# A graph network on one core: the edge MLP's second layer by unit, places within a tile moved from the sort to the first neighbour sum, and fewer register checks

**Trace summary.** The page is one execution under the profiler, slowest core; times in us unless marked ns, Lnnn a source line. Parts: engine busy times, 40 slices in busy tenths (PEclk is TensorE's granted clock), DMA queues, the critical chain, the costliest instruction groups (busy, mean ns, idle before and its releaser), DMA issues. The chain is left out here.

```text
span 13828.7 us, 264009 instructions
## 1 busy us (share of the span) xinstructions
PE 7824.1 (57%) x53283; PEld 6951.6 (50%) x53485; DVE 6598.9 (48%) x20359; ACT 6172.1 (45%) x21313; POOL 7858.9 (57%) x8162
## 2 busy tenths in 40 slices
PE   5777777775444444444444886666664187444443
PEld 4666666664444444444333775555553187333333
DVE  6777777776222223222223776555554766222222
ACT  4666666665333332000001776777775176222222
POOL 3555555554777776777774102777775000777776
PEclk8888888887666666666666997666665599666666
DMA  2111111111222222222222223444445654222222
GB/s 65 51 50 51 51 51 51 50 51 47 52 52 52 52 52 56 52 52 52 52 52 55 63 62 89 125 125 127 124 126 103 57 157 127 51 52 52 52 52 57
DMA packets 911962, 950.70 MB, mean 69 GB/s; under 512 B 389311, under 2 KB 650396, under 8 KB 911772
## 3 DMA queue, kind: packets, MB, share of 16 engines
q0 software_dynamic: 260160, 534.29, 14.5%
q1 hardware_dynamic: 651740, 415.73, 12.8%
HBM read 813.62 MB, written 135.81 MB: 69 GB/s over the span
## 5 line engine op out<-in xcount | busy, mean ns | idle before, releaser
L626 POOL DMA_INDIRECT sum_sage_rows<-tabH,sum_sage_index_stage x3232 | 3051.5, 944 | 1171.6 <-issue 1002.3
L451 PE MATMUL sum_sage_acc<-sum_sage_rows,sum_sage_onehot 128*128 128x130 f32 (+1 forms) x8000 | 1696.5, 401 | 2165.8 <-DMA sum_sage_rows<-tabH,sum_sage_index_stage 2150.9
L451 PEld LDWEIGHTS sum_sage_acc<-sum_sage_rows,sum_sage_onehot 128*128 128x128 f32 x8000 | 1595.2, 306 | 2244.2 <-issue 2242.3
L1011 POOL DMA_INDIRECT mlp_ga<-tabA,mlp_index_stage x1616 | 1620.3, 1003 | 1491.1 <-ACT mlp_index_stage L1100 1031.5
L626 POOL DMA_INDIRECT sum_gcn_rows<-tabX,sum_gcn_index_stage x1616 | 1532.3, 948 | 1258.7 <-SPq L612 741.3
L1800 POOL DMA_INDIRECT sorted_edges<-sort_record,sort_rank x1616 | 1568.3, 970 | 633.6 <-issue 459.6
L418 DVE TENSOR_TENSOR sum_sage_onehot<-sum_sage_local_keys,sum_sage_iota_row 128x512 f32<-128x512 f32 x1000 | 678.8, 687 | 2228.2 <-PE sum_sage_acc L451 2210.4
L451 PE MATMUL sum_gcn_acc<-sum_gcn_rows_scaled,sum_gcn_onehot 128*128 128x128 f32 x4000 | 856.7, 405 | 1202.5 <-ACT sum_gcn_rows_scaled L648 1202.5
L451 PEld LDWEIGHTS sum_gcn_acc<-sum_gcn_rows_scaled,sum_gcn_onehot 128*128 128x128 f32 x4000 | 805.8, 310 | 1253.4 <-issue 1252.4
L648 ACT ACTIVATE sum_gcn_rows_scaled<-sum_gcn_rows,kept_one_w 128x128 f32<-128x128 f32 x1616 | 494.0, 388 | 1496.8 <-DMA sum_gcn_rows<-tabX,sum_gcn_index_stage 1496.8
L418 DVE TENSOR_TENSOR sum_gcn_onehot<-sum_gcn_local_keys,sum_gcn_iota_row 128x512 f32<-128x512 f32 x500 | 339.7, 688 | 1148.9 <-PE sum_gcn_acc L451 1141.8
(11 more groups left out here) (415 smaller groups left out, 17629.1 us busy)
## 6 DMA issues: line engine op xcount, KB each, us to landing
sum_attention_values<-sorted_edges SPq DMA_DIRECT2D x101, 1024.0 KB
mlp_target_rows<-dst_row SPq DMA_DIRECT2D x202, 256.0 KB
sum_sage_rows<-tabH,sum_sage_index_stage POOLq DMA_INDIRECT x3232
query_sums_target_rows<-dst_row SPq DMA_DIRECT2D x202, 256.0 KB, 3.2
sort_target_rows<-dst_row SPq DMA_DIRECT2D x202, 256.0 KB
sort_source_rows<-src_row SPq DMA_DIRECT2D x202, 256.0 KB
sort_low_rows<-src_low_row SPq DMA_DIRECT2D x202, 256.0 KB
mlp_ga<-tabA,mlp_index_stage POOLq DMA_INDIRECT x1616
```

The source lines that it names most:

```text
L451: pe.matmul(self.acc[:, bank, 0:self.width], self.onehot[:, j, :], row(j), start=j == 0, stop=j == S - 1).then_inc(self.product_done, 1)
L626: pool.indirect_dma_start(data[:, q, j, 0:C], None, source, bass.IndirectOffsetOnAxis(ap=stage[:, q, j:j + 1], axis=0),).then_inc(landed[q ...
L1011: pool.indirect_dma_start(ga[:, p, j, :], None, tabA, bass.IndirectOffsetOnAxis(ap=stage[:, p, j:j + 1], axis=0),).then_inc(landed[p], 16)
```

**Timings so far.**

- median of 3 runs: 13842.33 us (13838.68 to 13848.35)
- the profiled execution, its own time: 13830.68 us
- its span in the profile: 13828.7 us

**Computes.**

```python
h = relu(layernorm(x))                         # before each layer
# 1: edge MLP
ef = concat([h[src], h[dst]])                  # per edge
m = leaky(layer_norm(ef @ w1 + b1, g1, be1))
m = leaky(layer_norm(m @ w2 + b2, g2, be2)) * edge_weight
x = x + segment_sum(m, dst)
# 2: two SAGE convolutions: the mean of h[src] over dst, twice
aggr = segment_sum(h[src], dst) / max(count, 1)
h1 = relu(aggr @ W1_l + b1_l + h @ W1_r)       # then the same with W2
# 3: attention: scores per edge, softmax by source, sum by source
h_prime = segment_sum(alpha_mean * h_proj[col], row)
# 4: GCN with normalised edge weights, sum by target
```

**Patch.** In the MLP the second layer's steps go by unit where they went by half a unit. Each scatter one-hot is compared from keys and tile base in one operation, without the local keys. `unit_visits` drops the runtime checks of the three values that it reads and adds one on the first. The places within a tile (`within`) are worked out in the first neighbour sum and kept. In the sort the turned one-hot of the low digit moves from two ScalarE passes to one on VectorE.

```diff
     _, (before, after, shift) = nc.values_load_multi_w_load_instructions(
-        table[0:1, bass.ds(at, 3)], engines=[eng.engine], min_val=0, max_val=2 * top)
-    return before, after, shift - top
+        table[0:1, bass.ds(at, 3)], engines=[eng.engine], min_val=0, max_val=2 * top,
+        skip_runtime_bounds_check_because=COUNTED)
+    return nc.s_assert_within(before, 0, top), after, shift - top
...
-            dve.wait_ge(self.onehot_ready, v * groups + groups)
-            dve.tensor_scalar(self.local[:], self.keyF[:, bass.ds(first, S)], self.z.tile_base[:, bass.ds(a, 1)], None,
-                              ALU.add).then_inc(self.local_ready, 1)
-            dve.wait_ge(self.local_ready, v + 1)
             for h in range(groups):
                 dve.wait_ge(self.product_done, v * S + (h * G + G))
-                dve.tensor_tensor(self.onehot[:, h * G:h * G + G, :], bcast(self.local[:, h * G:h * G + G], P),
-                                  bcast_mid(self.iota[:], G), ALU.is_equal).then_inc(self.onehot_ready, 1)
+                dve.scalar_tensor_tensor(out=self.onehot[:, h * G:h * G + G, :],
+                                         in0=bcast(self.keyF[:, bass.ds(first + h * G, G)], P),
+                                         scalar=self.z.tile_base[:, bass.ds(a, 1)], in1=bcast_mid(self.iota[:], G),
+                                         op0=ALU.add, op1=ALU.is_equal).then_inc(self.onehot_ready, 1)
...
+    def places(self, dve, u, p):
+
+        if not opening(u):
+            dve.wait_ge(self.compared, u)
+            dve.wait_ge(self.within_ready, u)
+        dve.tensor_copy(self.key8[:], self.z.srcF[:, bass.ds(u * S, S)]).then_inc(self.keyed, 1)
+        dve.wait_ge(self.keyed, u + 1)
+        dve.wait_ge(self.src_in[p], parity_count(u, p))
+        for j in range(S):
+            ins = dve.scalar_tensor_tensor(out=self.same[:, j, :], in0=self.src_rows[:, p, j * P:(j + 1) * P],
+                                           scalar=self.key8[:, j:j + 1], in1=self.earlier, op0=ALU.is_equal,
+                                           op1=ALU.mult, accum_out=self.within[:, j:j + 1])
+        ins.then_inc(self.compared, 1)
+        dve.wait_ge(self.compared, u + 1)
+        dve.tensor_copy(self.z.within[:, bass.ds(u * S, S)], self.within[:]).then_inc(self.within_ready, 1)
...
                     scatter.vector(dve, g * S, g * 4)
+                    if counts is not None:
+                        counts.places(dve, g, q)
...
+                    dve.wait_ge(std1, u * 2 + 2)
+                    dve.reciprocal(rstd[:, :, 0, :], std[:, :, 0, :]).then_inc(r1, 1)
+                    dve.wait_ge(r1, u + 1)
                     for q in range(2):
                         g = u * 2 + q
-                        dve.wait_ge(std1, g + 1)
-                        dve.reciprocal(rstd[:, q, 0, :], std[:, q, 0, :]).then_inc(r1, 1)
-                        dve.wait_ge(r1, g + 1)
...
+                def normal2(u, p):
+                    dve.wait_ge(std2, u * 2 + 2)
+                    dve.reciprocal(rstd[:, :, 1, :], std[:, :, 1, :]).then_inc(r2, 1)
+                    dve.wait_ge(r2, u + 1)
+                    for q in range(2):
+                        for j in range(G):
+                            ins = dve.scalar_tensor_tensor(out=y2[:, q, j, :], in0=psH[:, q, j, :],
+                                                           scalar=rstd[:, q, 1, j:j + 1], in1=rowsb[:, 0, :],
+                                                           op0=ALU.mult, op1=ALU.mult)
                     ins.then_inc(y2_ready, 1)
+
+                def message(u, p):
+                    dve.wait_ge(y2_ready, u + 1)
+                    dve.tensor_tensor(y3[:].rearrange("p q j f -> p (q j) f"), y2[:].rearrange("p q j f -> p (q j) f"),
+                                      bcast_mid(rowsb[:, 1, :], S), ALU.add).then_inc(y3_ready, 1)
+                    dve.wait_ge(y3_ready, u + 1)
                     if not opening(u):
+                        dve.wait_ge(weighted_ready, u * 2)
+                    dve.scalar_tensor_tensor(out=out[:], in0=y3[:], scalar=SLOPE, in1=y3[:], op0=ALU.mult, op1=ALU.max
+                                             ).then_inc(out_ready, 1)
...
-                       (lambda u, p: layer2(u, p, 0), 2), (lambda u, p: leaky1(u, p, 0), 1),
-                       (lambda u, p: layer2(u, p, 1), 2), (lambda u, p: leaky1(u, p, 1), 1),
+                       (normal2, 2), (lambda u, p: leaky1(u, p, 0), 1), (lambda u, p: leaky1(u, p, 1), 1), (message, 2),
                        (lambda u, p: scatter.vector(dve, u * S, u * 4), 3))
...
 # the MLP's TensorE, layer 2
                         if not opening(u):
-                            pe.wait_ge(y2_ready, g - 1)
+                            pe.wait_ge(y2_ready, u)
...
 # the sort
                     for j in range(G):
                         e = q * G + j
-                        dve.scalar_tensor_tensor(out=same[:, q, j, :], in0=src_rows[:, p, e * P:(e + 1) * P],
-                                                 scalar=key[:, p, e:e + 1], in1=earlier[:], op0=ALU.is_equal,
-                                                 op1=ALU.mult, accum_out=within[:, q, j:j + 1])
...
+                def low_turned(u, p):
+                    dve.wait_ge(low_in[p], parity_count(u, p))
+                    if not peeled(u):
+                        dve.sem_inc(freed, 1)
+                        dve.wait_ge(based, u * 2 - 2)
+                    dve.tensor_scalar(lowT[:, p, :, :].rearrange("p j e -> p (j e)"), low_rows[:, p, :],
+                                      z.node_col[:, 0:1], 4.0, ALU.is_equal, ALU.mult).then_inc(lowT_ready, 1)
+
+                skewed(dve, NS, (one_hots, 0), (low_turned, 0), (lambda u, p: ranks(u, p, 0), 1), (next_place, 0),
                        (lambda u, p: ranks(u, p, 1), 1), (lambda u, p: lookup.vector(dve, u, p), 0))
...
-                def low_turned(u, p):
-                    act.wait_ge(low_in[p], parity_count(u, p))
-                    act.sem_inc(act_waited, 1)
-                    if not opening(u):
-                        act.wait_ge(lowT_ready, u)
-                    act.activation(distance[:], low_rows[:, p, :], ACT.Abs, bias=less_node[:]).then_inc(distances, 1)
-                    act.wait_ge(distances, u + 1)
-                    if not peeled(u):
-                        act.wait_ge(based, u * 2 - 2)
-                    act.activation(lowT[:, p, :, :].rearrange("p j e -> p (j e)"), distance[:], ACT.Relu, bias=four[:],
-                                   scale=-4.0).then_inc(lowT_ready, 1)
```

More of the change, by code:

```diff
@@ L21 @@
 EPS = 1e-5
+COUNTED = "find_tiles adds up at most A visits for each unit, and a shift lies within A of the visits before it"
 IN_TILES = "a visit's tile lies between the lowest and the highest tile of keys below the number of nodes"
@@ L375, in __init__ @@
         self.acc = m.psum("acc", [P, 2, 512])
-        self.local = m.sb("local_keys", [P, S])
-        self.local_ready = m.sem("local_ready")
         self.onehot_ready = m.sem("onehot_ready")
@@ L522, in __init__ @@
         self.low, self.high = m.sb("low_onehot", [P, 2, S, P], F16), m.sb("high_onehot", [P, 2, S, z.A], F16)
-        self.tiles, self.acc = m.psum("tiles_row", [P, z.A]), m.psum("counts", [P, z.A])
+        self.src_rows, self.key8 = m.sb("source_rows", [P, 2, S * P], I16), m.sb("source_key8", [P, S])
+        self.same, self.within = m.sb("same", [P, S, P]), m.sb("within8", [P, S])
+        self.rows_psum, self.acc = m.psum("digit_rows", [P, z.A + P]), m.psum("counts", [P, z.A])
+        self.tiles, self.earlier = self.rows_psum[:, 0:z.A], self.rows_psum[:, z.A:z.A + P]
+        self.src_in = [m.sem(f"source_rows_in{p}") for p in range(2)]
+        self.keyed, self.compared, self.within_ready, self.waited = (m.sem(s) for s in (
+            "keyed", "compared", "within_ready", "within_waited"))
         self.links, self.digits_ready = m.sem("digit_links"), m.sem("digits_ready")
@@ L529, in start_vector @@
         link = Link(dve, self.links)
-        link(dve.tensor_scalar(self.tiles[:], self.z.tile_base[:], -1.0 / P, None, ALU.mult))
+        link(dve.tensor_scalar(self.tiles, self.z.tile_base[:], -1.0 / P, None, ALU.mult))
+        link(dve.tensor_scalar(self.earlier, self.z.iota[:], self.z.node_col[:, 0:1], None, ALU.is_lt))
         link(dve.tensor_copy(self.key[:], self.z.srcF[:]))
@@ L540, in vector, with sync @@
         dve.tensor_tensor(self.high[:, p, :, :], bcast(self.high_digit[:, bass.ds(u * S, S)], self.z.A),
-                          bcast_mid(self.tiles[:], S), ALU.is_equal).then_inc(self.high_ready, 1)
+                          bcast_mid(self.tiles, S), ALU.is_equal).then_inc(self.high_ready, 1)
+    def sync(self, sp, u, p):
+        if not peeled(u):
+            sp.wait_ge(self.compared, u - 1)
+            sp.sem_inc(self.waited, 1)
```

(56 more changed lines are left out.)

**Outcome.** The kernel now needs 5.0% less time.

The changed kernel takes 13163.13 us (median of 3 runs, 13153.93 to 13166.32) against 13842.33 us before: a ratio of 0.9503, 95% interval 0.949 to 0.9516. That is 679 us faster, where 252 us had been forecast. The profiled execution took 13166.32 us, its span is 13164.7 us.

What follows compares the result with a forecast made beforehand. The prediction took VectorE to bound the edge MLP and GpSimd all gather stages. Its terms summed as 13842 - 200 - 70 + 20 - 10 = 13582 us, stated as 13590 us, range 13440 to 13770.

Steps and rivals of the forecast that it cites:

- the MLP, forecast at 200 us: Edge MLP: 1.3 us a unit saved over 202 units is 260 us, counted as 200 us.
- the stages priced at 10 us together: Stages other than edge MLP, sort and first neighbour sum: together 10 us saved.
- That VectorE limits the MLP: Edge MLP: VectorE is the limit, waiting only about 75 us in 1,000 and losing 174 us to issue before two reads.
- The checks, sized at 0.5 us: Edge MLP: of 2.7 us of issue a unit, the dropped checks were estimated to take 0.5 us, on TensorE too.
- The merged steps at 1.0 us a unit: Edge MLP: two reciprocals and the local keys go, bias and leaky passes merge; 1.0 us saved a unit.
- the new order at nothing: Edge MLP: layer 1's leaky passes come before the message and feed TensorE earlier; no time was given for it.
- TensorE's 11.6 us a unit: Edge MLP: TensorE is busy 11.6 us of the unit, so the 260 us saving was counted as 200.
- The local keys, 0.24 us and a hand-over for each visit: Edge MLP: dropping them saves 0.24 us and the hand-over behind them, 1.25 times a unit.
- The sort at -70 us: Sort: most of GpSimd's 41.5 us wait for records and 5.8 us for ranks in 900 us goes; 70 us saved.
- The first neighbour sum at +20 us: First neighbour sum: VectorE rises from about 5 to 9 us a unit, under the gathers' 10.1; 20 us lost.
- The strongest way to the other side: First neighbour sum +380 us from delayed one-hots, TensorE-bound MLP gives only 100 us: 14120 us; slower by over 0.2%: 0.10.

**Why the prediction was right in direction and too small.**

The prediction said faster, 13590 us with a range of 13440 to 13770 us; measured were 13163.13 us. The main cause of the outcome is two things of like size. The dropped register checks: taken out of the kernel before by themselves they give 491 us (13836.88 to 13345.87 us). And the MLP's new order with its merged steps: the change with the checks put back still gains 422 us, 364 of them in the MLP. The two overlap, by 153 us in the MLP and 69 us in the sort, so that the whole is 679 us. The miss lies in two terms: the MLP, forecast at 200 us, gave 476, and the stages priced at 10 us together gave 165, in the query sums and the attention sum.

- **That VectorE limits the MLP, with issue time ahead of its reads.** Right: that issue time fell from 2.7 to 0.7 us a unit, and the MLP from 3153.8 to 2678.2 us.
- **The checks, sized at 0.5 us for the MLP's two reads together.** This is the first step that failed. With the checks alone dropped, the issue time ahead of the two reads fell by 0.72 and 0.75 us, and the MLP by 265 us, 1.3 us a unit. The issue rows of before (104.0 and 70.2 us for 64 units) gave only the whole, 2.7 us; the share of the checks in it was guessed. It is more than half. The sum has a slip besides: 1.0 us for the merged steps and 0.5 us for the checks are 1.5 us a unit, where the prediction went on with 1.3. That is 0.2 us a unit, 40 us over the stage.
- **The other stages, priced at 10 us together.** Failed for the same reason. The query sums read the visits once a unit on VectorE: in the trace before, 137.9 us of issue stand there ahead of the lookup one-hots in 750 us, a row that the prediction did not draw on. With the checks alone dropped the query sums took 125 us less and the attention sum 37 us less. With the checks put back on TensorE's reads alone, the query sums took no longer and the attention sum 35 us longer, so in the first it is VectorE's reads that counted and in the second TensorE's.
- **The merged steps at 1.0 us a unit, and the new order at nothing.** The first is near: VectorE's busy time fell by 0.85 us a unit (11.3 to 10.5); the hand-overs, which busy time leaves out, come on top. As for the order, the prediction noted that layer 1's leaky passes now come before the message and feed TensorE earlier, and gave it no time. This is the second step that failed. With the message put ahead of the leaky passes again, the same instructions, the MLP takes 271 us more (2678.2 to 2949.0): TensorE waits 211.4 us of 1,000 for those passes instead of 31.3, and ScalarE's roots, which VectorE needs for the next unit, come late in turn. With layer 2 by halves again, which puts each leaky pass behind half of layer 2 and undoes the merging too, the MLP takes 186 us more.
- **TensorE's 11.6 us a unit as a reason to cut 260 us to 200.** Wrong. A gain of 1.3 us would have left a unit at 14.3 us and the measured one is 13.1, both above 11.6, so this figure held nothing back. It also hung on the clock. Granted was 0.85 of 2.4 GHz in the MLP before, a mixture of the levels 1.2 and 2.4 GHz, and 0.96 after; busy time a unit fell to 10.3 us with the same products. The trace before shows it within two units: 16 products of the sum took 3.78 us in one and 2.05 us in the next. After a wait of 2.80 us eight products of layer 2 took 1.92 us, without it 1.05 us. The Trainium skill (TensorE: Matmul & The Clock Gate, Part 1: The HAM clock gate) says that the gate passes pulses by how busy the array has recently been; the traces agree in that the clock rose from 0.85 to 0.96 as TensorE's idle time shrank from 249 to 217 us of 1,000. The sum of idle time does not settle the level, though: with the message first it was 250 us as before, and the granted clock 0.90.
- **The local keys, 0.24 us and a hand-over for each visit.** Put back in the changed kernel they cost the MLP 25 us and the kernel 9, which is not clear of noise, since the comparison in one operation takes 751 ns where it took 690, twice a visit, and VectorE waits for others by then.
- **The sort at -70 us.** -42 us was measured. The mechanism was right, as GpSimd's waits for records fell from 41.5 to 14.6 us of 900; the size was too large. Dropping only the checks gives -58 us there, the change with the checks back -53 us, both -42 us. So the smaller load of VectorE and ScalarE is worth something alone and nothing on top of the checks: at about 2,090 us the stage is filled by the scatters (672.8 us busy and 209.2 us of issue in 900).
- **The first neighbour sum at +20 us.** Right in the mechanism and near in size: +11 us in the first sum, +14 us over both, and 8 to 16 us in the first sum of every kernel here that has the moved comparisons. Eight comparisons a unit lie under gathers that take 10.1 us a unit. That those go from 943 to 946 ns each is not their doing: with the same comparisons and all checks back the median gather of both sums takes 944 ns, as before the change.
- **The strongest way to the other side**, one-hots late in the first neighbour sum and the MLP held by TensorE, did not occur: in the first neighbour sum TensorE waits 426.6 us of 1,000 for gathered rows and 3.8 us for one-hots, and in the MLP it idles 217 us of 1,000.

Why the two gains overlap in the MLP is not shown. After the change GpSimd's time in a unit is eight gathers with their issue, 8 x (1118 + 296) ns = 11.3 us, and 1.9 us of waiting for indices, together the measured 13.1 us; but a sum over an engine's own busy and idle time always gives that. Two things point to the gathers. TensorE waits 53.5 us of 1,000 for gathered rows, where it waits 4.7 us with all checks back and not at all before; and the wait for indices fell from 334.4 to 141.6 us. It did not go, because ScalarE copies a unit's indices only when TensorE is through with the gathered rows of two units earlier, so gathers and products form a ring. No run took the gathers away or gave them a third buffer.

**What to carry to other kernels.**

Where an engine that limits a stage reads loop bounds from memory in each turn, look at the issue time ahead of the first instruction of the loop, in every stage that has such a loop, and price the checks from it: here that gap gave up 0.73 us for each read, and the checks 491 us in all. In a pipeline by units, put first on the busiest engine the operation that another engine is waiting for: the same instructions in another order were worth 271 us here, and with the wrong order the merged steps were slower than the halves by 85 us. And do not take another engine's busy time as a fixed floor while its clock is below full: here it shrank from 11.7 to 10.3 us a unit with the same products.

**What the runs showed of the hardware that was not expected.**

- About four instructions fewer for each read took 0.73 us off VectorE's issue time, about 0.19 us each; with TensorE's checks alone put back the page counts 255816 instead of 249756 instructions, exactly 4 for each of 1,515 reads, and 33 us came back in the MLP, none in the query sums, 35 us in the attention sum.
- The mean gather of the MLP takes longer in the kernels with the new order: 1001 ns at 512 gathers in 1,000 us before, 1118 ns at 609 after, 1141 ns at 589 with all checks back. The median stays at 945 to 948 ns; a few gathers grow, the longest from 1.45 to 3.1 us. The cause is open.
- A comparison of 128x512 in f32 with a scalar added first takes 751 ns as one operation, without the addition 690. One addition of 128x1024 takes 1218 ns, one of 128x512 701.
